# An adaptive-norm attention and ternary feed-forward block on eight cores: transposed scores, embedding on TensorE, bf16 turns and new orders

**Trace summary.** One profiled execution on the slowest core, in us unless ns is written; L12 is line 12 of the kernel. 1 busy time (PEld: TensorE's weight loads), 2 busy tenths in 40 slices (PEclk: granted clock), 3 DMA queues, 4 the chain that ended last, 5 costly groups with the idle time before them and its releaser, 6 DMA issues.

```text
span 101.5 us, 1705 instructions; the slowest of 8 cores (93.9 to 101.5 us)
## 1 busy us (share of the span) xinstructions
PE 73.4 (72%) x546; PEld 51.8 (51%) x546; DVE 72.0 (71%) x162; ACT 68.8 (68%) x145; POOL 27.6 (27%) x28
## 2 busy tenths in 40 slices
PE   0006105999992599995768559999999997979870
PEld 0006004778880488773636447777766543544520
DVE  1043585999569403979994996796899789989820
ACT  5040209436479688799999898799899969993300
POOL 2000000706044531992954020300203293000000
PEclk9999999999987556999999985999999999999999
DMA  2989899999999999931999000000000000000202
GB/s 64 277 119 168 187 350 402 407 334 308 316 322 315 322 306 341 384 147 30 325 381 380 32 6 0 0 0 6 0 0 6 0 0 0 0 6 0 101 9 103
DMA packets 4025, 16.38 MB, mean 161 GB/s; under 512 B 432, under 2 KB 432, under 8 KB 3888
## 3 DMA queue, kind: packets, MB, share of 16 engines
q1 hardware_dynamic: 4016, 16.26, 50.2%
HBM read 15.74 MB, written 0.52 MB: 160 GB/s over the span
## 4 chain that ended last, share of the span: by engine, by line
PE 41%; DMA 28%; SPq 13%; ACT 5%; issue 5%; DVE 4%; DVEq 0%; ACTq 0%
DMA w_qkv_raw<-in_w_qkv 19%; DMA w_raw<-in_w 9%; PE bank L622 8%; PE bank L707 6%; PE bank L754 5%; PE bank L735 5%; SPq L352 5%; SPq L350 5%; PE bank L660 4%; PE bank L687 4%; SPq L361 3%; PE bank L634 2%; PE bank L671 2%; PE bank L648 2%; DVE neg_max L872 2%
## 5 line engine op out<-in xcount | busy, mean ns | idle before, releaser
L510 ACT ACTIVATE junk<-w_raw 128x1408 int8<-128x1408 f32 (+2 forms) x11 | 15.1, 1369 | 3.5 <-DMA w_raw<-in_w 3.4
L660 PE MATMUL bank<-ident,probs 128*128 128x128 f32 x64 | 9.7, 288 | 2.8 <-DVE o_f L900 2.2
L406 POOL TENSOR_SCALAR w_int<-w_raw,w_scale 128x1408 int16<-128x1408 f32 (+2 forms) x6 | 9.2, 1539 | 6.9 <-DVE w_scale L926 6.9
L735 PE MATMUL bank<-w_raw,y_t 128*128 128x512 bf16 (+1 forms) x48 | 10.4, 362 | 0.8 <-ACT y_t L530 0.8
L872 DVE TENSOR_REDUCE neg_max<-bank 128x2 f32<-128x512 f32 x16 | 10.4, 681 | 0.3 <-PE bank L648 0.3
L660 PEld LDWEIGHTS bank<-ident,probs 128*128 128x128 f32 x64 | 7.4, 147 | 5.3 <-ACT probs L485 3.7
L483 ACT ACTIVATE probs<-bank,neg_max 128x256 f32<-128x256 f32 x16 | 7.8, 484 | 1.6 <-DVE neg_max L872 1.6
L590 PE MATMUL bank<-w_qkv_hi,x_hi 128*128 128x512 f32 x12 | 4.6, 520 | 5.8 <-ACT w_qkv_hi L439 5.8
L380 POOL TENSOR_TENSOR x_lo<-scratch,x_hi 128x256 fp32r<-128x256 f32 x2 | 3.4, 1716 | 19.5 <-DVE x_hi L812 19.5
L398 POOL TENSOR_TENSOR x_lo<-o_f,x_hi 128x256 fp32r<-128x256 f32 x4 | 3.3, 821 | 19.2 <-DVE x_hi L904 16.4
L570 PE MATMUL bank<-ident,qk 128*128 128x128 f32 x8 | 1.9, 424 | 8.6 <-DVE qk L808 8.6
(11 more groups left out here) (125 smaller groups left out, 191.1 us busy)
## 6 DMA issues: line engine op xcount, KB each, us to landing
w_raw<-in_w SPq DMA_DIRECT2D x8, 704.0 KB, 22.0
w_qkv_raw<-in_w_qkv SPq DMA_DIRECT2D x6, 512.0 KB, 13.5
w_raw<-in_w SPq DMA_DIRECT2D x3, 768.0 KB, 9.0
emb_sb<-in_w_emb SPq DMA_DIRECT2D x4, 512.0 KB, 11.5
wout_raw<-in_w_out SPq DMA_DIRECT2D x1, 1024.0 KB, 24.9
x_in<-in_x SPq DMA_DIRECT2D x1, 512.0 KB, 4.2
w_raw<-in_w SPq DMA_DIRECT2D x1, 512.0 KB, 7.3
out<-x_in SPq DMA_DIRECT2D x2, 256.0 KB, 2.0
```

Of the source, the lines that this page charges most:

```text
L406: pool.tensor_scalar(int_piece(k), flat(src), w_scale[:, m:m + 1], 0.0, ALU.mult, ALU.add)\
L510: act.activation(junk[:, n % 2, 0:flat(src).shape[1]], flat(src), ACT.Abs, accum_out=abs_part[:, k:k + 1]).then_inc(READY[name]["act"], 1)
L660: ins = pe.transpose(bank[BANK[name, k]][:, at_:at_ + P], probs[:, k % SLOTS, j, tk * P:(tk + 1) * P], ident[:, :])
L735: ins = pe.matmul(bank[BANK[name, k]][:, 0:width], y_t[:, q, t * P:(t + 1) * P], w[:, q, lo:lo + width], start=(q == 0), stop=(q == KC - 1))
```

**Starting point.**

| quantity | value |
|---|---|
| time, median of 3 (lowest to highest) | 107.79 us (106.28 to 108.6) |
| profiled execution: span of the slowest core | 101.5 us |
| spans of all 8 cores | 93.9 to 101.5 us |
| mean granted TensorE clock, by core | 0.932 to 1.000 |
| busy: TensorE matmul, weight load | 73.4 us (72%), 51.8 us (51%) |
| busy: VectorE, ScalarE, GpSimd | 72.0 us (71%), 68.8 us (68%), 27.6 us (27%) |
| HBM read | 15.74 MB |
| transfer rate at 10 to 40 us, and at 60 to 90 us | 335, 323, 318 GB/s; 3, 2, 2 GB/s |
| chain that ended last, by engine | PE 41%, DMA 28%, issue queue of SyncE 13%, ACT 5%, DVE 4% |

**Reference program.**

```python
def block(x, emb, W_emb, b_emb, g_norm, W_qkv, g_q, g_k, W_out, w1, w2, w3):
    scale, shift = split(emb @ W_emb + b_emb, 2)
    xn = rms_norm(x, g_norm) * (1 + scale) + shift
    q, k, v = heads(xn @ W_qkv)                      # 16 heads of 32
    q, k = rms_norm(q, g_q), rms_norm(k, g_k)
    o = softmax(q @ k.T * 32 ** -0.5) @ v
    y = o + o @ W_out
    # bitlinear(a, w): a rounded to 8 bits by its row's maximum, w to -1, 0, 1 by its mean |w|
    h = silu(bitlinear(y, w1)) * bitlinear(y, w3)    # hidden width 1408
    return x + bitlinear(h, w2)
```

**Change tried.**

- Embedding: the sums on VectorE become products on TensorE (`emb`), with a copy (`keep_e`) and a second small product (`sum_e`) that adds the four quarters.
- Scores twice: `smax` makes the scores as before, only for their maxima; these are turned (`turn_m`, `keep_m`), and `st` makes the scores again with the keys on the partitions and adds the negated maxima by a product with `pick`. One exponential of 512 elements writes `probs_t` directly; `turn_p`, `keep_p` and `probs` are gone.
- Denominators: `den`, products with ones; for the first half of the heads GpSimd adds the two key tiles first (`pre`). VectorE turns, inverts and turns back (`turn_d`).
- Projection: three products as before, now by chunk (`ph`, `pl`). y and h are rounded to int16, cast to bf16 (`bf_y`, `bf_h`) and turned in bf16. The feed-forward part of the second token tile has four column parts instead of three. Results are added and stored in halves.
- w_qkv comes in 8 pieces (four of 256 KB, four of 512 KB), w1, w3 and w2 in another layout in HBM; the pack shrinks from 526 to 142 columns and is issued by ScalarE.
- All lists of steps and the banks are new.

```diff
 "sp":
-        load_x 0 / load_pack 0 / load_emb 0 / load_emb 2 / load_qkv 0 / load_qkv 1 / load_emb 1 / load_qkv 2
-        load_emb 3 / load_ffn 1 / load_qkv 3 / load_ffn 0 / load_qkv 5 / load_ffn 3 / load_qkv 4 / load_ffn 2
-        load_ffn 5 / load_ffn 7 / load_ffn 6 / load_out 0 / load_ffn 4 / load_ffn 9 / load_ffn 11 / load_ffn 8
-        load_ffn 10 / store 0 / store 1
+        load_x 0 / load_x 1 / load_emb 2 / load_emb 3 / load_emb 0 / load_qkv 2 / load_emb 1 / load_qkv 3 / load_qkv 0
+        load_qkv 1 / load_qkv 4 / load_qkv 5 / load_ffn 6 / load_qkv 7 / load_qkv 6 / load_ffn 7 / load_out 0
+        load_ffn 2 / load_ffn 4 / load_ffn 1 / load_ffn 3 / load_ffn 0 / load_ffn 5 / load_ffn 11 / load_ffn 8
+        load_ffn 9 / load_ffn 10 / store 0 / store 1 / store 2 / store 3
...
 @block.scalar
                 elif name == "exp":
-                    act.activation(probs[:, k % SLOTS, 0, :], bank[BANK[use]][:, 0:TOKENS], ACT.Exp,
-                                   bias=neg_max[:, t, col:col + 1], accum_out=den[:, t, col:col + 1])
-                    act.activation(probs[:, k % SLOTS, 1, :], bank[BANK[use]][:, TOKENS:2 * TOKENS], ACT.Exp,
-                                   bias=neg_max[:, t, col + 1:col + 2], accum_out=den[:, t, col + 1:col + 2])\
-                       .then_inc(empty[BANK[use]], 1)
+                    act.wait_ge(*filled("st", k))
+                    act.activation(probs_t[:, k, :], bank[BANK["st", k]][:, :], ACT.Exp)\
+                       .then_inc(empty[BANK["st", k]], 2)
...
 @block.tensor
+                elif name == "emb":
+                    for c in range(KC):
+                        ins = pe.matmul(bank[BANK[name, k]][HD * c:HD * c + HD, 0:2 * P], cond_cols[:, c, :],
+                                        emb_sb[:, k, c, :], start=True, stop=True)
+                elif name == "sum_e":
+                    for j in range(2):
+                        ins = pe.matmul(bank[BANK[name, k]][:, j:j + 1], emb_part[:, k, j * P:(j + 1) * P],
+                                        pick_col[:, 0:1], start=True, stop=True)
...
-                elif name == "turn_p":
-                    for tk in range(TT):
-                        for j in range(2):
-                            at_ = (2 * tk + j) * P
-                            ins = pe.transpose(bank[BANK[name, k]][:, at_:at_ + P],
-                                               probs[:, k % SLOTS, j, tk * P:(tk + 1) * P], ident[:, :])
+                elif name == "turn_m":
+                    for t in range(TT):
+                        ins = pe.transpose(bank[BANK[name, k]][:, t * P:(t + 1) * P], top[:, k, t, :], ident[:, :])
+                elif name == "st":
+                    half, tk = divmod(k, 2)
+                    for c in range(2):
+                        for r in range(QUADS):
+                            pe.matmul(bank[BANK[use]][:, c * TOKENS:(c + 1) * TOKENS],
+                                      qk_t[rows, half, 1, c, tk * P:(tk + 1) * P], qk_t[rows, half, 0, c, :],
+                                      start=True, stop=False)
+                        if c == 0:
+                            pe.wait_ge(*drained("turn_m", half))
+                        for r in range(QUADS):
+                            ins = pe.matmul(bank[BANK[use]][:, c * TOKENS:(c + 1) * TOKENS], pick[rows, c, :],
+                                            top_t[rows, half, :], start=False, stop=True)
+                elif name in ("pv", "den"):
+                    for c in range(2):
+                        for r in range(QUADS):
+                            part = v_sb[:, tk, h * HD:(h + 1) * HD] if name == "pv" else ones[:, 0:HD]
+                            weights = probs_sum[:, r, :] if summed else probs_t[:, QUADS * k + r, :]
+                            ins = pe.matmul(bank[BANK[use]][HD * r:HD * r + HD, c * TOKENS:(c + 1) * TOKENS], part,
+                                            weights[:, c * TOKENS:(c + 1) * TOKENS], start=first and c == 0, stop=last,
+                                            skip_group_check=True)
...
 @block.vector
-                elif name == "keep_p":
-                    dve.tensor_copy(probs_t[:, k % SLOTS, :], bank[BANK["turn_p", k]][:, :])\
-                       .then_inc(empty[BANK["turn_p", k]], 1)
+                    dve.tensor_reduce(top[:, half, t, HD * r:HD * r + 2], halves(bank[BANK["smax", k]][:, :]), AX.X,
+                                      ALU.max, negate=True).then_inc(empty[BANK["smax", k]], 2)
+                elif name == "turn_d":
+                    dve.transpose(den_col[:, k, :], bank[BANK["den", k]][:, :]).then_inc(empty[BANK["den", k]], 2)
+                    dve.reciprocal(den_inv[:, k, :], den_col[:, k, :].rearrange("p (b j) -> p b j", j=HD)[:, :, 0])
+                    dve.transpose(den_row[:, k, :].rearrange("p (b j) -> p b j", j=HD),
+                                  den_inv[:, k, :].unsqueeze(2).to_broadcast([P, HEADS, HD])).then_inc(den_chain, 1)
...
                 elif name == "round_h":
-                    dve.tensor_scalar(h_f[:, t, lo:lo + width], h_f[:, t, lo:lo + width], h_kap[:, t:t + 1], MAGIC,
-                                      ALU.mult, ALU.add).then_inc(READY[name]["dve"], 1)
+                    dve.tensor_scalar(h_i[:, t, lo:lo + width], h_f[:, t, lo:lo + width], h_kap[:, t:t + 1], None,
+                                      ALU.mult).then_inc(READY[name]["dve"], 1)
+                elif name == "bf_h":
+                    dve.tensor_copy(h_b[:, t, lo:lo + width], h_i[:, t, lo:lo + width]).then_inc(READY[name]["dve"], 1)
```

More of the change, by code:

```diff
@@ L46 @@
     """,
     "pe": """
[L48 to L70, removed]
@@ L71 @@
+        turn_h 3 / out 6 / out 5 / out 4 / out 3
     """,
@@ L81 @@
 ORDER = {engine: steps_of(text) for engine, text in ORDER_TEXT.items()}
[L84 to L88, removed]
+BANKS = {
+    "emb": [1, 3, 0, 1], "sum_e": [1, 3, 0, 0], "turn_x": [2, 4, 0, 3], "qkv": [5, 0, 4, 3, 2, 1],
+    "turn_qk": [0, 5, 4, 3], "smax": [5, 0, 6, 7, 0, 4, 6, 7, 6, 2, 7, 1, 0, 6, 5, 3],
+    "st": [6, 7, 2, 1, 3, 5, 4, 0, 0, 7, 4, 3, 4, 1, 0, 6], "turn_m": [4, 0], "pv": [5, 3], "den": [7, 1],
+    "proj": [5, 1], "total": [2, 1, 3], "turn_y": [3, 5], "gate_up": [3, 6, 5, 3, 6, 1, 6, 1, 5, 6, 5, 5, 1, 7],
+    "turn_h": [3, 4, 5, 1, 3, 7, 4], "out": [5, 4],
+}
 def uses_of(step):
     name, k = step
[L93 to L100, removed]
+    if name in ("qa", "qb"):
+        return [("qkv", 2 * (k // 8) + k % 2)]
+    if name in ("smax", "st"):
+        return [(name, 4 * k + r) for r in range(4)]
+    if name in ("pv", "den"):
+        return [(name, k // 2)]
+    if name in ("ph", "pl"):
+        return [("proj", k // 4)]
+    if name == "out":
+        return [("out", PARTS[k][0])]
     return [step] if name in BANKS else []
@@ L122, in count, with of, latest @@
 def count(engine, name, k):
-    return [j for n, j in ORDER[engine] if n == name].index(k) + 1
+    return of(engine, name).index(k) + 1
+def of(engine, name):
+    return [j for n, j in ORDER[engine] if n == name]
+def latest(engine, name, ks):
+    return max(ks, key=lambda k: count(engine, name, k))
 def block_ffn(nc, x, pack, w_emb, w_qkv, w_out, w1, w2, w3, out):
@@ L309, in wait_free, with chunks_of, scaled, bf @@
         def wait_free(*use):
[L311 to L331 removed]
+            wait(nc.tensor, empty[BANK[use]], 2 * PLACE[use])
+        def chunks_of(k):
+            t, lo, width = PARTS[k]
+            return t, lo // P, (lo + width) // P
+        def scaled(k):
+            use = ("pv", k // 2)
+            return empty[BANK[use]], 2 * PLACE[use] + (1 if count("dve", "scale_o", k) < count("dve", "scale_o", k ^ 1) else 2)
+        def bf(b):
+            return bank[b][:, 0:256].bitcast(BF16)
+        def part_of(o, t, half):
             return o[:, 2 * half:2 * half + 2, t * P:(t + 1) * P]
@@ L335, in halves, with parts_of, h_scaled @@
             return o.rearrange("p (c n) -> p c n", c=2)
-        WARM_BANK = 7
-        NEWTON, MEAN_CHAIN, Y_CHAIN, H_CHAIN = 3, 3, 3, 3
+        NEWTON, MEAN_CHAIN, Y_CHAIN, DEN_CHAIN = 3, 3, 3, 2
+        H_CHAIN = [3, 4]
+        def parts_of(t):
+            return sorted([k for k in range(len(PARTS)) if PARTS[k][0] == t], key=lambda k: count("dve", "hmax", k))
+        def h_scaled(t):
+            return sum(H_CHAIN[0:t + 1])
         first_w2 = next(k for name, k in ORDER["sp"] if name == "load_ffn" and k >= 8)
@@ L362, in step @@
                 elif name == "store":
-                    sp.wait_ge(*drained("out", k))
-                    sp.dma_start(out_v[:, k, :], x_in[:, k, :]).then_inc(stored, 16)
+                    t, half = divmod(k, 2)
+                    cols = slice(half * D // 2, (half + 1) * D // 2)
+                    sp.wait_ge(added, count("dve", "add", k))
+                    sp.dma_start(out_v[:, t, cols], x_in[:, t, cols]).then_inc(stored, 16)
             for name, k in ORDER["sp"]:
```

(74 more changed lines are left out.)

730 lines of the change are left out of this document (363 added, 367 removed).

**Predicted.** It took weight transfers to bound the q/k/v stage, and TensorE, VectorE and ScalarE together attention; 5 + 7 + 1 + 1 = 14 us, less 2 kept back, gave 107.8 - 12 = 95.8 us, between 90 and 102.

**After the run.** Faster: a run takes 5.9% less time than it did.

The changed kernel takes 101.3 us (median of 4, 100.7 to 102.3) where the kernel before takes 107.35 us (median of 4, 106.28 to 108.6) on the same chip: ratio 0.9407, interval 0.9274 to 0.9541. On a second chip it took 100.65 against 103.63 us, ratio 0.9778 (0.9716 to 0.984). So the new kernel's time hardly differs between the two chips, and the size of the gain depends on the chip by way of the kernel before. On a further chip the kernel before took 107.93 us, and in five of its seven executions there two to four cores had a granted clock of 0.83 to 0.88; whether that also stands behind the 107.35 us is not known, since clocks were not listed for those executions. Some executions of either kernel are slower, with lower granted clocks on some cores, and the ratios leave those out.

What follows compares the result with a forecast made beforehand.

Steps and rivals of the forecast that it cites:

- 2 kept back: Whole kernel: 2 us withheld from the 14 us sum because maxima, turn, second scores and exponentials form one serial chain per half.
- Earlier weights, 5 us: Stage before attention: 1.6 MB less ahead of the last q/k/v weights at 320 GB/s saves 5 us.
- The embedding's microsecond: Embedding stage: sums leave VectorE (7.3 us), but only 1 us counted, since transfers bound that stage.
- Attention, 7 us: Attention: of 15 us taken off ScalarE, 7 us counted on the path, as VectorE and TensorE bind beside it.
- ScalarE loses 15 us, about half of it on the path: Attention: ScalarE loses sums (6.9 us), copies (3.9) and exponential time (4.5), 15 us in all; 7 counted.
- all of the gain but 2 us reaches the end: Whole kernel: of 14 us summed savings, 12 us shorten the time, 107.8 to 95.8 us.
- the 20.8 us behind the last projection: Gated feed-forward part: needs 20.8 us more after the last projection group ends at 80.69 us before the change.
- The serial chain as a risk: Attention: chain and repeated scores idle ScalarE 5.4 us per half, throttled TensorE doubles its 20 us; would end at 114 us.
- bf16 turns, 1 us: Turns in bf16: save a little on TensorE and add casts, 1 us net at most.

**Why the prediction was right in direction and twice too large.**

The forecast was 95.8 us (90 to 102) from 107.8, faster with chance 0.89. Measured were 101.3 us from 107.35 on one chip (ratio 0.94) and 100.65 from 103.63 on another (0.98). Its 12 us were 5 for earlier q/k/v weights, 7 for attention, 1 for the embedding and 1 for the bf16 turns, less 2 kept back.

- **Earlier weights, 5 us: too large.** The last cast of w_qkv starts 3.4 us sooner on the median core and 3.3 on the slowest, the first maximum only 1.8 us sooner (2.5 on the slowest). Between them VectorE is held by GpSimd: a Newton step on 128 x 32 elements that takes 0.19 us took 2.26 us, ending with GpSimd's 2.4 us remainder. With 1.4 MB of other weights put ahead of the last q/k/v weights, six of eight cores had these steps free and reached their first maximum at 35.0 to 37.0 us; two had them held and reached it at 41.0 and 41.5. The embedding's microsecond is within the same stage and cannot be seen apart.
- **Attention, 7 us: near the number by luck.** From the first maximum to the last product with v the slowest core went from 30.6 to 23.9 us and the median from 28.3 to 23.4. But 3.6 us of what TensorE no longer does there is half of the projection, which only moved behind. Up to the last projection product the median went from 34.0 to 36.5 us. The step "ScalarE loses 15 us, about half of it on the path" did not hold as a mechanism: the kernel before with ScalarE's 6.9 us of sums taken away needed as long for attention (27.8 us at best, 28.0 with them) and was no faster by the median (104.0 against 102.8 us). What else made the stage shorter, the turns and copies that are gone on TensorE and VectorE, is argued by elimination and was not tested by itself. On the slowest cores of before there is something more: VectorE waited 1.5 to 2.9 us, amid its maxima, for the transfer of a w2 piece, and TensorE ran at the lower clock level for 3.4 to 6.8 us. With that step of VectorE moved behind the maxima, attention took 28.4 to 29.4 us on all eight cores.
- **The step that failed: all of the gain but 2 us reaches the end.** The forecast read the 20.8 us behind the last projection as fixed, and they were, but it took the projection to follow attention as before. It did not look at what lay under attention. Before, half of the projection ran between attention products of the second token tile, and only 5.7 us lay between the last product with v and the last projection product. After, heads are taken in halves over both token tiles, so no output row is complete until the end, and these 5.7 us became 13.3: 7.5 us given back, which is more than the median core's gain in attention. And the rounds of w1 and w3, of which before three were done by 41 us (core 0), now stand on GpSimd exactly there (8.6 us in a row). They hold VectorE: two clips took 1.68 and 1.52 us instead of 0.51, and a rounding 0.87 instead of 0.29. After 3.1 to 3.4 us of idle TensorE ran at the lower clock level for 6.8 us (on the slowest core from 0.9 us behind the projection's first product): 0.43 us a product instead of 0.23. On two of sixteen cores, which waited as long, the clock stayed up, and the stretch took 11.7 and 12.0 us.
- **The serial chain as a risk: half right.** The maxima, turn, second scores and exponentials did become a chain, but it ran in 23 to 24 us on every core, without the loss that 2 us were kept back for. The loss came behind it.
- **bf16 turns, 1 us: nothing.** From the last projection product to the last product of the feed-forward part it is 17.5 us before and 17.6 after.

The main cause of the outcome: the stage from the first maximum to the last product with v became 5 to 7 us shorter, and the stretch behind it took 7.5 us back, so a median core's span did not fall (96.7 to 97.8 us in the two profiles, 97.7 to 97.3 over executions on one chip). What is left is the slowest core, 101.3 to 98.7 us there: its q/k/v weights land 3.3 us sooner (first maximum 2.5 us sooner in the two profiles), and neither a wait for a transfer nor the lower clock level stands in its attention. How these two share the gain is not shown. That GpSimd's load lengthens the stretch is shown by the run that left out most of its rounds (0.7 us to the first projection product instead of 3.5 to 3.8, 9.0 us to the last instead of 11.7 to 13.8, median core 94.0 instead of 97.3 us). It accounts for 4.3 of the 7.5 us; the other 3.2 us remain with the rounds left out, where all 24 projection products still stand behind attention. The run that put the output ahead of the clips started the projection 3 us sooner and then waited for GpSimd, 103.5 us in all. By the traces of the changed kernel GpSimd acts by holding VectorE: on all sixteen cores it had finished its rounds 0.23 us before VectorE gave it the next input. One thing stays open: why the kernel before took 107.35 us on the first chip and 103 on two others, where its profiled core would give 103.4 by span plus 1.9 us.

**What to carry to other kernels.**

When a loop order changes, look at what ran underneath the stage that gets shorter: work that was hidden there comes out behind it, and the next stage's preparation lands in the same place. On eight cores that share their memory, compare the median core beside the slowest one: a change can leave the typical core as it was and still gain on the slowest. A wait for a transfer in the middle of a busy engine's list is one thing to look for there. And before work is moved to an idle GpSimd, look at which short VectorE operations of a chain lie under it, since a 0.2 us step cost 2.3 us here.

**What the runs showed of the hardware that was not expected.**

- A GpSimd instruction held small VectorE operations to its own end: 0.19 us became 2.26 to 2.39 us for steps with two SBUF inputs, two of five casting clips took 1.68 and 1.52 us instead of 0.51, and the 16 maxima out of PSUM stayed at 677 to 694 ns.
- It need not read: beside a memset by GpSimd over 128 x 6144 int16 (5.2 us) one VectorE cast of 128 x 256, 0.38 us without it, took 5.5 us. It had started 0.17 us before that memset, during a shorter one.
- The weights' later arrival by 1.4 MB made the median core 3.3 us faster (97.3 to 94.0 us): on six cores GpSimd's casts and remainders no longer lay over VectorE's first Newton steps, and on the two slowest they did.
- The same idle of 3.1 to 3.4 us ahead of the projection was followed by the lower clock on fourteen of sixteen cores, and not on two.
